# Routing, B and x moved one unit later in a fused LoRA and mixture-of-experts kernel

### What is the reference?

```python
Bx = einsum('bni,bri->bnr', x, B[ids])
y = einsum('bnr,bor->bno', Bx, A[ids])
top_vals, top_idx = top_k(einsum('bsh,he->bse', y, gate_w), 2)
w_e = softmax(top_vals) scattered to the 8 experts
out = x + einsum('bseo,bse->bso', einsum('bsh,eho->bseo', y, expert_w), w_e)
```

### What does the change do?

All three routing stages begin one unit later: B times x in units 3 to 6, logits and routing in units 4 to 7, transposes of G in units 5 to 7 and, for the last duo, between the last window and P4 of unit 7. The loads of B and x follow: all of unit 3's W now goes ahead of B, and each duo's x behind the first quarter of the next unit. The five inner finals move half a unit later each, and the order of the bank pairs behind the last unit is turned.

```diff
--- before.py
+++ after.py
@@ -22,6 +22,7 @@
 A_FIRST = 2
 W_BUFFERS = 7
 PLAIN_UNITS = 2
+ROUTE_FROM = 3
 CHAIN = 4
 SUMS = 4
 PARTS = 4
@@ -108,7 +109,7 @@
 
 
     finals = [(b, 0) for b in range(NB)] + [(b, 1) for b in range(NB)]
-    window_final = {(5, "mid"): 0, (5, "end"): 1, (6, "mid"): 2, (6, "end"): 3, (7, "mid"): 4}
+    window_final = {(5, "end"): 0, (6, "mid"): 1, (6, "end"): 2, (7, "mid"): 3, (7, "end"): 4}
     INSIDE = len(window_final)
     OUTSIDE = list(range(INSIDE, 2 * NB))
 
@@ -117,13 +118,17 @@
         return d * DUO if 0 <= d < NB // DUO else None
 
     def BxT_duo(u):
-        return duo(u - FIRST_FAST)
+        return duo(u - ROUTE_FROM)
 
     def sums_duo(u):
-        return duo(u - FIRST_FAST - 1)
+        return duo(u - ROUTE_FROM - 1)
 
     def g_duo(u):
-        return duo(u - FIRST_FAST - 2)
+        return duo(u - ROUTE_FROM - 2)
+
+
+    LAST_DUO = NB - DUO
+    assert g_duo(LAST) == LAST_DUO - DUO
 
     with ExitStack() as ctx:
         def sb(name, shape, dt=F32):
@@ -185,7 +190,7 @@
 
 
         final_banks = [ps_F] * INSIDE
-        turn = [[ps_B, ps_L], ps_F, [ps_X, ps_Y], [ps_Z, ps_W]]
+        turn = [[ps_X, ps_Y], [ps_Z, ps_W], [ps_B, ps_L], ps_F]
         final_banks += [turn[i % 4] for i in range(len(OUTSIDE))]
 
         def before_in_banks(f):
@@ -316,10 +321,11 @@
             sp.dma_start(gate_sb[:].rearrange("p k e -> p (k e)"), gate_w).then_inc(gate_landed, DMA)
             sp.dma_start(ids_sb[:], ids.rearrange("(a b) -> a b", a=1).to_broadcast([P, NB])).then_inc(ids_landed, DMA)
             load_W(1, R21)
-            for q in (R11, R12, R22, R21):
-                load_W(2, q)
+            for u in (2, 3):
+                for q in (R11, R12, R22, R21):
+                    load_W(u, q)
             sp.dma_start(B_sb[:].rearrange("p a n -> p (a n)"), B).then_inc(B_landed, DMA)
-            for u in range(3, UNITS):
+            for u in range(4, UNITS):
                 load_W(u, R11)
                 if BxT_duo(u - 1) is not None:
                     for d in range(DUO):
@@ -466,9 +472,13 @@
                     exps(sums_duo(u))
                 copy_chain(u, "U4")
                 store_final(u, "mid")
+                if u == LAST:
+                    copy_GT(LAST_DUO)
             for ah in range(2):
                 whole_rows(LAST, ah)
                 first_rows(LAST, ah)
+                if ah == 0:
+                    store_final(LAST, "end")
             act.wait_ge(F_added, 2 * OUTSIDE[-1] + 2)
             store(act, OUTSIDE[-1], CB // 2, CB - 1)
 
@@ -789,8 +799,10 @@
 
             def g_transposes(b):
                 pe.wait_ge(routed, (b // DUO + 1) * ROUTE_OPS)
-                if b + 2 * DUO <= NB:
+                if b < LAST_DUO:
                     pe.wait_ge(BxT_copied, b // DUO + 2)
+                else:
+                    pe.wait_ge(GT_copied, LAST_DUO)
                 for j in range(DUO * J):
                     last = nc.tensor.transpose(ps_B[:, j * P:(j + 1) * P], G[:, j, :, :].rearrange("p e r -> p (e r)"), ident[:])
                 last.then_inc(GT_done, 1)
@@ -802,12 +814,12 @@
                 g = before_in_banks(f)
                 if g is not None:
                     pe.wait_ge(F_added, 2 * g + 2)
-                if final_banks[f] is turn[0]:
+                if final_banks[f] is turn[2]:
                     pe.wait_ge(GT_copied, NB)
-                elif final_banks[f] is turn[2]:
+                elif final_banks[f] is turn[0]:
                     pe.wait_ge(part_made, part_at(LAST, "C11"))
                     pe.wait_ge(chain_copied, chain_at(LAST, "U4"))
-                elif final_banks[f] is turn[3]:
+                elif final_banks[f] is turn[1]:
                     pe.wait_ge(part_made, part_at(LAST, "C21"))
                 if f == OUTSIDE[-1]:
                     pe.wait_ge(F_added, 2 * LAST_BANK_HAD + 2)
@@ -894,6 +906,8 @@
                 if BxT_duo(u) is not None:
                     BxT_product(BxT_duo(u))
                 window(u, "end")
+                if u == LAST:
+                    g_transposes(LAST_DUO)
                 product_P4(u)
             for f in OUTSIDE:
                 final(f)
```

### Where does the old version spend its time?

How to read it: one execution, slowest core, us unless ns; L and a number is a source line. 1 busy time by engine, 2 the same in 40 slices (tenths; PEclk the granted TensorE clock), 3 DMA queues, 4 the chain that set the end, 5 groups by cost and what they waited for, 6 DMA issues and landing times.

```text
span 158.5 us, 3248 instructions
## 1 busy us (share of the span) xinstructions
PE 149.0 (94%) x1247; PEld 100.9 (64%) x1247; DVE 108.4 (68%) x217; ACT 88.3 (56%) x158; POOL 29.2 (18%) x47
## 2 busy tenths in 40 slices
PE   5889999997989799999998999999999999999990
PEld 5556666665645465567556765667666666888880
DVE  3031112039955599599949996979969995999781
ACT  0000375946897379668966787609856697920000
POOL 4000000000750016001720181200302010233310
PEclk9999999999999999999999999999999999999999
DMA  4999999999999999999999989993284004239977
GB/s 122 389 426 426 407 381 418 422 416 430 420 416 422 424 420 411 399 428 414 412 403 428 414 364 325 322 425 145 27 327 178 4 2 165 99 140 400 364 291 266
DMA packets 9520, 51.86 MB, mean 327 GB/s; under 512 B 1185, under 2 KB 1825, under 8 KB 4513
## 3 DMA queue, kind: packets, MB, share of 16 engines
q1 hardware_dynamic: 8352, 48.57, 76.3%
q10 hardware_dynamic: 1152, 3.08, 5.0%
HBM read 43.26 MB, written 8.39 MB: 326 GB/s over the span
## 4 chain that ended last, share of the span: by engine, by line
PE 65%; DMA 16%; ACT 8%; issue 4%; DVE 4%; SPq 1%; DVEq 0%
PE ps_X L698 16%; DMA W_sb<-W_dram 16%; PE ps_W L698 11%; PE ps_Z L698 9%; PE ps_F L818 9%; PE ps_Y L698 8%; ACT M_sb L272 5%; ACT M_sb L265 3%; PE ps_B L818 2%; PE ps_X L818 2%; PE ps_L L818 2%; PE ps_B L775 1%; PE ps_Z L818 1%; PE ps_W L818 1%; PE ps_Y L818 1%
## 5 line engine op out<-in xcount | busy, mean ns | idle before, releaser
L597 DVE TENSOR_TENSOR W_sb<-W_sb 128x2048 f32<-128x2048 f32 x24 | 55.4, 2310 | 3.8 <-PE ps_Z L698 1.9
L265 ACT COPY M_sb<-C_sb 32x512 f32<-32x512 f32 x60 | 37.0, 616 | 12.5 <-DVE C_sb L631 7.0
L272 ACT COPY M_sb<-C_sb 16x512 f32<-16x512 f32 x60 | 37.0, 616 | 0.9
L698 PE MATMUL ps_X<-W_sb,S 128*64 128x256 f32 x192 | 23.2, 383 | 0.8 <-ACT U_sb L423 0.8
L698 PE MATMUL ps_X<-W_sb,A_T 128*64 128x256 f32 x160 | 21.7, 387 | 0.4 <-DMA W_sb<-W_dram 0.4
L698 PE MATMUL ps_Y<-W_sb,A_T 128*64 128x256 f32 x160 | 21.2, 380 | 0.5 <-DMA W_sb<-W_dram 0.5
L698 PE MATMUL ps_W<-W_sb,A_T 128*64 128x256 f32 x160 | 21.3, 383 | 0.1
L391 POOL COPY M_now<-M_sb 128x512 f32 x16 | 11.9, 750 | 48.9 <-PE ps_F L818 30.0
L364 POOL COPY B_now<-B_sb 128x128 f32 x8 | 5.9, 735 | 71.7 <-DMA B_sb<-B_dram 37.6
L698 PEld LDWEIGHTS ps_X<-W_sb,S 128*64 128x64 f32 x192 | 13.1, 137 | 9.2 <-ACT U_sb L423 2.2
L698 PEld LDWEIGHTS ps_X<-W_sb,A_T 128*64 128x64 f32 x160 | 11.8, 138 | 6.2 <-issue 1.0
(11 more groups left out here) (96 smaller groups left out, 141.9 us busy)
## 6 DMA issues: line engine op xcount, KB each, us to landing
W_sb<-W_dram SPq DMA_DIRECT2D x31, 1024.0 KB, 14.4
x_keep<-x_dram SPq DMA_DIRECT2D x8, 1024.0 KB, 13.6
out_dram<-x_keep SPq DMA_DIRECT2D x10, 512.0 KB, 3.3
out_dram<-x_keep ACTq DMA_DIRECT2D x5, 512.0 KB, 4.3
W_sb<-W_dram SPq DMA_DIRECT2D x2, 256.0 KB, 4.0
W_sb<-W_dram SPq DMA_DIRECT2D x1, 512.0 KB, 5.5
B_sb<-B_dram SPq DMA_DIRECT2D x1, 512.0 KB, 16.0
A_T<-A_dram ACTq DMA_DIRECT2D x2, 160.0 KB, 4.2
```

Source lines behind the costliest of these rows:

```text
L265: last = copy(*rows_from(1 - odd, u, ah, j))
L272: last = copy(*first_rows_from(odd, u, ah, j))
L597: nc.vector.tensor_tensor(out, a, b, ALU.subtract).then_inc(W_sums, 1)
L698: return nc.tensor.matmul(acc[e * T:(e + 1) * T, 0:N], lhs[:, e:e + FOUR, :].rearrange("p a r -> p (a r)"), W_sb[buffer_of[u, q]][:, k, e, ...
```

### How fast was the old version?

| what | value |
|---|---|
| median of 3 runs | 159.88 us |
| profiled execution | 160.21 us |
| its span | 158.5 us |
| PE busy | 149.0 us (94%) |
| DVE (VectorE) busy | 108.4 us (68%) |
| ACT (ScalarE) busy | 88.3 us (56%) |
| POOL (GpSimd) busy | 29.2 us (18%) |
| DMA | 51.86 MB, mean 327 GB/s |
| chain that ended last | PE 65%, DMA 16%, ACT 8%, issue 4%, DVE 4% |

### What was expected?

The prediction took TensorE to bound the kernel, busy for 149.0 of 158.5 us. It summed 0.07 us early, 0.3 of waiting for G and 0.1 for a switch to about +0.5 us: 160.3 us, range 159.1 to 161.5.

### Did it help?

New time over old: 1.0044, so close to no change.

The kernel after takes 160.85 us (median of 22 runs, 160.51 to 161.21) against 159.81 us for the kernel before (22 runs in the same sessions, 159.39 to 161.44). The ratio is 1.0044, with a 95% interval of 1.0023 to 1.0065: a little slower. What lifts those seven isn't known: the one profile of before is of an execution of 160.21 us, and no run of the kernel after lies above 161.21.

What follows compares the result with a forecast made beforehand.

Steps and rivals of the forecast that it cites:

- the main trade: Units 2 and 6: B times x, 1.87 us, leaves a gap in unit 2 and costs its whole time in unit 6.
- TensorE bounds the kernel, no product goes, so only idle time counts: Whole kernel: TensorE is busy for 149.0 of 158.5 us; only its idle time can be won or lost.
- P4 of unit 2 will wait about 0.93 us for ScalarE's copy of P7: Unit 2: without B times x, P4 starts at 48.95 us, not 48.02, leaving 0.93 us idle.
- the forecast's 1.8: Start of unit 3: near 50.9 us instead of 52.69, so 1.8 us sooner.
- The gain of the load order is spent on ScalarE: Unit 2: the 0.86 us wait for W goes, but P4 waits 0.93 us for ScalarE's copy.
- Units 3 to 5 trade alike: Units 3 to 5: as in unit 2, a filler leaves the unit where ScalarE's chain sets the pace; no size of its own.
- The last transposes ahead of P4 wait 0.3 us for G, and a switch of operands costs 0.1: Unit 7: G's last transposes, ahead of P4, wait 0.3 us; one more operand switch costs an estimated 0.1 us.
- The last inner add holds back C21 and the outer finals by 1.3 us: Behind the last unit: VectorE's add before the row copies delays C21 and M; 1.3 us more, 161.6 us.

### Why was the prediction right, and where its reason was not?

The forecast was 160.3 us, a change of about +0.5 us within a range of 159.1 to 161.5; measured were 160.85 us, +1.04. The direction and the main trade were right, one step named too small a part of the cause, and one term of the sum was too small; the range took in what they missed. In a unit P3 is the first and P4 the last of seven products of W; U2 and P7 are tiles that ScalarE copies, T4 and C21 sums that VectorE makes, G the routed matrix that the last stage transposes; an outer final is the work on an output block behind the last unit.

**The main cause of the measured outcome.** B times x and the logits were moved out of units that had idle time on TensorE into units that have next to none. The first B times x was free in unit 2: with three quarters of it left out there, the kernel before took 159.91 us, no less than before. The last one costs its time in unit 6, where the change puts it: with three quarters of it left out there, the kernel after took 159.71 us, 1.14 us less. In the traces, units 2 and 3 lose 1.87 us of B times x and 0.57 us of logits, 2.44 us in all, but unit 4 begins only 1.77 us sooner, counted from unit 2. From unit 4 to the first outer final the kernel then takes 2.81 us more: the 2.44 us that were moved there, 0.29 us of waiting for the last G, and 0.08 us besides, net of 0.17 us less of waiting ahead of unit 5. The loss is 2.81 - 1.77 = 1.04 us, and that is also the difference of the medians. For B times x the price was found by leaving it out; for the logits it is read from the traces alone.

**TensorE bounds the kernel, no product goes, so only idle time counts.** Right: PE is busy for 149.0 and 148.7 us, and most of the loss can be read off the waits. From unit 2 to the first outer final they sum to 2.28 us before and 3.19 us after, 0.91 of the 1.04 us.

**P4 of unit 2 will wait about 0.93 us for ScalarE's copy of P7.** Right as a row: 1.07 us were measured, and with the 0.86 us wait for W gone, unit 3 begins 1.79 us sooner, as the forecast's 1.8 had it.

**"The gain of the load order is spent on ScalarE."** This step failed as a cause: ScalarE alone does not hold these units. With ScalarE relieved of 12 row copies in units 2 and 3, its waits were gone, unit 3 began 1.5 us sooner still, and the time was 160.86 us, unchanged: the wait for W ahead of unit 4 grew from 0.31 to 2.41 us. The forecast took it that W, loaded ahead of B and x, would simply be early. It did not ask what stands at the head of the queue: the last quarter of unit 3's W can't be loaded before VectorE's sum T4 of unit 2 has freed its buffer at 45.73 us, and B, x and unit 4's W stand behind it. Before, the same load waited too, 10.2 us, but with B and two x already on their way. The DMA engines moved 43 GB/s from 43 to 47 us where they had moved 416. With B and the first x put ahead of that load the time fell to 160.31 us, which is half of the loss back. After the stall the queue did not catch up before unit 4: from 47 to 66 us it moved 408 GB/s, where the kernel before had moved 415. What ScalarE costs once the queue no longer stalls isn't known, since both reliefs were not tried together. The Trainium skill's page "HBM Reference", section "Specifications (TRN2)", puts a core that streams alone at about 425 GB/s, bounded by its 16 DMA engines; the 416 and 408 GB/s here agree.

**"Units 3 to 5 trade alike"**, by which the forecast meant that a moved product only leaves a gap that ScalarE sets, is the term that was too small. The forecast gave the whole early part 0.07 us, 1.87 us of work moved against 1.8 gained, and put no price on the logits that leave unit 3; it measured 2.44 - 1.77 = 0.67. Unit 2 idles as much as before (1.62 us of waits against 1.63), but unit 3, without the logits that filled it, now waits 0.73 us for the copy of U2 and 0.31 us for W, where before it waited 0.24 us for VectorE. That some of this lies with the queue is shown, by the 0.54 us that filling it gave back; what is left of the loss after that was not divided further.

**The last transposes ahead of P4 wait 0.3 us for G, and a switch of operands costs 0.1.** Right in the trace: 0.29 us of waiting, and 0.08 us that are left over, not shown to be the switch. As a cost it is not established. With the transposes behind P4 the outer finals began 0.34 us sooner, but the second of them then waited 0.29 us for VectorE's part sum C21, and the time was 160.69 us, 0.16 less than the kernel after, too little to be told from nothing.

**The last inner add holds back C21 and the outer finals by 1.3 us**, the forecast's way to a slower end, did not happen in the kernel after: PE waits for nothing in its outer finals. It stands just behind, as the 0.29 us show that came up with the transposes moved.

**What the load order was worth.** With the products moved but the loads as before, the kernel took 161.92 us. So all of the change but the loads costs about 2.1 us (161.92 - 159.81), and the new load order gives 1.07 us of it back.

### What carries over to other kernels?

Work that sat in an engine's idle time was free here, and in a full stage it cost nearly its length: price a moved product by the waits it leaves behind and by those it meets, not by its length alone. When a wait is found at a product, look for the one just behind it before naming a cause; here ScalarE's waits of 0.33, 1.07 and 0.73 us stood ahead of a wait for W that took over in full, growing from 0.31 to 2.41 us. The Trainium skill's page "Perfetto Trace Analysis", section "Optimization Strategy", tells to follow a gap to the semaphore that ends it and to make that dependency finish sooner; this case's trace agrees on the finding of the gap, but with ScalarE's part of the gaps gone nothing was gained, 160.86 against 160.85 us. In a queue that issues loads in order, a load that must wait for a buffer belongs behind the loads that can go at once; here that gave 0.54 us.

### What did the runs show of the hardware?

The same 1.87 us product had a price between none and its full length according to its place, with PE shown as 94% busy in both kernels: the busy share tells nothing of that. And filling the 4 us in which the DMA engines stood nearly idle was worth 0.54 us, not 4, because the next wait, 0.63 us for the quarter of W that had been put back, came up at once and ScalarE's 1.07 us stayed.
